# Order of work in a decoder's self attention: statistics, second tokens and mask products moved

**Profiler page.** How to read it: one execution, slowest core, us unless ns; L and a number is a source line. 1 busy time by engine, 2 the same in 40 slices (tenths; PEclk the granted TensorE clock), 3 DMA queues, 4 the chain that set the end, 5 groups by cost and what they waited for, 6 DMA issues and landing times. The chain is left out here.

```text
span 631.3 us, 9696 instructions
## 1 busy us (share of the span) xinstructions
PE 567.0 (90%) x3440; PEld 446.5 (71%) x3440; DVE 387.5 (61%) x916; ACT 291.2 (46%) x660; POOL 296.3 (47%) x290
## 2 busy tenths in 40 slices
PE   2758898998989979999999999999999959989996
PEld 1535575675657668888888888888888839964444
DVE  6563577677676486645766466654757547855662
ACT  3123451632744556645776357653776414133430
POOL 0507734542663446631786138750496310655560
PEclk9978898998988979999999999999999995799899
DMA  8852555465924046512633347141420009188335
GB/s 275 216 196 78 192 216 182 133 215 175 313 93 149 20 126 189 133 34 79 173 83 82 91 143 184 19 76 40 167 68 1 0 11 394 62 186 199 107 107 181
DMA packets 52978, 85.00 MB, mean 135 GB/s; under 512 B 25698, under 2 KB 34612, under 8 KB 52036
## 3 DMA queue, kind: packets, MB, share of 16 engines
q1 hardware_dynamic: 49284, 71.10, 35.7%
q0 software_dynamic: 2656, 11.91, 8.3%
q10 hardware_dynamic: 992, 1.38, 0.7%
HBM read 63.20 MB, written 30.09 MB: 148 GB/s over the span
## 5 line engine op out<-in xcount | busy, mean ns | idle before, releaser
L1448 POOL TENSOR_TENSOR xprob<-xprob,erec 128x375 f32<-128x375 f32 x112 | 90.3, 813 | 136.1 <-DVE erec L1227 135.8
L915 ACT ACTIVATE xprob<-s_ps,nmax 128x375 f32<-128x375 f32 x112 | 64.3, 575 | 59.7 <-DVE nmax L1222 56.9
L1222 DVE TENSOR_REDUCE nmax<-s_ps 128x1 f32<-128x375 f32 x112 | 59.6, 538 | 0.0
L59 PE MATMUL k_ps<-ow,ctx_hl 128*112 128x512 f32 x128 | 52.5, 410 | 2.8 <-DVE ctx_hl L1217 2.1
L1441 POOL TENSOR_TENSOR prob<-prob,rec 112x1792 f32<-112x1792 f32 x8 | 25.5, 3186 | 54.7 <-DVE rec L1163 54.7
L1217 DVE TENSOR_TENSOR ctx_hl<-k_ps,ctx_hl 128x448 fp32r<-128x448 f32 x32 | 20.0, 625 | 50.6 <-ACT ctx_hl L910 50.6
L61 PE MATMUL k_ps<-ow,ctx_hl 128*112 128x512 f32 x128 | 50.4, 394 | 0.0
L60 PE MATMUL k_ps<-ow,ctx_hl 128*112 128x512 f32 x128 | 50.2, 392 | 0.0
L1197 DVE TENSOR_TENSOR pt_hl<-f_ps,pt_hl 125x512 fp32r<-125x512 f32 (+1 forms) x67 | 41.7, 623 | 11.1 <-ACT pt_hl L887 10.0
L59 PE MATMUL s_ps<-kvt,qt_hl 128*128 128x376 f32 x112 | 44.9, 401 | 2.0 <-ACT xprob L915 1.0
L887 ACT CAST pt_hl<-f_ps 125x512 fp32r<-125x512 f32 (+1 forms) x67 | 35.7, 534 | 14.0 <-PE f_ps L645 13.7
(11 more groups left out here) (243 smaller groups left out, 1532.5 us busy)
## 6 DMA issues: line engine op xcount, KB each, us to landing
ow_raw<-ow_dram SPq DMA_DIRECT2D x16, 512.0 KB, 3.5
w<-w_dram SPq DMA_DIRECT2D x6, 1024.0 KB, 10.1
raw_b<-in_raw SPq DMA_DIRECT2D x8, 640.0 KB, 4.9
raw_m<-in_raw SPq DMA_DIRECT2D x8, 576.0 KB, 4.9
raw_q<-in_raw SPq DMA_DIRECT2D x8, 512.0 KB, 6.4
ow_dram<-bw_sb SPq DMA_DIRECT2D x8, 512.0 KB, 5.6
qw_raw<-aw_dram SPq DMA_DIRECT2D x16, 256.0 KB, 3.2
w_dram<-in_w POOLq DMA_DIRECT2D x8, 512.0 KB, 5.5
```

The source lines that it names most:

```text
L59: pe.matmul(out, a_hl[0], b_hl[0], start=start, stop=False, skip_group_check=True)
L915: act.activation(xprob[z][:, 0:L], s_bank(n, k)[:, 0:L], ACT.Exp, bias=nmax[:, z:z + 1], accum_out=esum[:, z:z + 1]).then_inc(xexp_done, 1)
L1222: dve.tensor_reduce(nmax[:, z:z + 1], s_bank(n, k)[:, 0:L], X, ALU.max, negate=True).then_inc(xmax_done, 1)
L1448: pool.tensor_tensor(xprob[z][:, 0:L], xprob[z][:, 0:L], erec[:, z:z + 1].broadcast_to([128, L]), ALU.mult).then_inc(xp_ready, 1)
```

**Timings so far.**

| | before |
|---|---|
| median of three runs | 631.06 us |
| profiled execution, own time | 633.17 us |
| its span in the trace | 631.3 us |
| granted TensorE clock, mean | 0.945 |
| PE busy | 567.0 us (90%) |
| DVE (VectorE) busy | 387.5 us (61%) |
| ACT (ScalarE) busy | 291.2 us (46%) |
| POOL (GpSimd) busy | 296.3 us (47%) |

**Task.**

```python
x = x + attn(layernorm(x))               # 16 heads of 32, 4 groups, rope, causal mask
x = x + xattn(layernorm(x), ctx_512)     # cross attention to 375 context rows, 16 heads
x = x + ffn(layernorm(x))                # 8 experts, top 2, and a shared one
# in attn:
scores = einsum('bkgtd,bksd->bkgts', Qg, K) * scale
scores = where(causal, scores, finfo.min)
out = einsum('bkgts,bksd->bkgtd', softmax(scores), V) @ Wp.T
# in xattn four weights act on the query side one after the other
# (Wq, w_kc_q, W_qr, and W_kr on the other side), and w_kc_kv, Wo on the output side
```

**Modification.** Three orders are changed; no instruction is added or removed.

- Round 0 on VectorE: the copy of the folded weight (m_sb) comes ahead of the first norm's statistics of the later images. These are cut in two: images 2 and 3 behind that copy, images 4 to 7 behind the first sums.
- The second tokens (turn_x2 on TensorE, x2_part_low on VectorE) come behind the scores and the shift of a round's second image, and no longer ahead of them.
- The four mask products of the scores go in the order of banks 3, 2, 1, 0, and each waits only for what frees its own bank.

```diff
             def scores(i, q):
                 b = 2 * i + q
-                pe.wait_ge(a_ready, b + 1)
-                pe.wait_ge(kvt_low, b + 1)
-                pe.wait_ge(b_copied, 2 * b + 2)
                 if b == 0:
                     pe.wait_ge(setup, 2)
-                for j in range(PER):
+                pe.wait_ge(at_copied, b + 1)
+                for j in reversed(range(PER)):
+                    if j == 2:
+                        pe.wait_ge(b_copied, 2 * b + 2)
+                    if j == 1:
+                        pe.wait_ge(kvt_low, b + 1)
+                    if j == 0:
+                        pe.wait_ge(a_ready, b + 1)
                     pe.matmul(s_ps[0:T, j, 0:HT], ident_bf[:, :], mask_bf[:, :, :].rearrange("p g k -> p (g k)"),
                               start=True, stop=False, skip_group_check=True)
                 pe.wait_ge(qkt_copied, 2 * b + 2)
@@ TensorE, round
                 query_weight(p + 1)
                 turn_context(p + 1)
+                turn_query_weight(p + 1)
+                scores(i, 1)
                 if i:
                     turn_x2(i, 0)
                     turn_x2(i, 1)
-                turn_query_weight(p + 1)
-                scores(i, 1)
             turn_probs(ROUNDS, 0)
@@ VectorE, round
                 rope(i, 1)
+                copy_scores_weight(p)
                 if i == 0:
-                    first_stats(2, B)
-                copy_scores_weight(p)
+                    first_stats(2, 4)
...
                 sums(i, 0)
+                if i == 0:
+                    first_stats(4, B)
                 if i:
                     add(i, 0)
                 copy_scores_weight(p + 1)
...
                 copy_query_weight(p + 1)
+                shift(i, 1)
                 if i:
                     x2_part_low(i, 0)
                     x2_part_low(i, 1)
-                shift(i, 1)
                 if more:
                     sums(i, 1)
```

**Forecast.** The ends of the waits in self attention, not the 90% busy TensorE, were taken to set the pace; 631.1 - 4.5 - 4 + 1.5 = 624.1 us, forecast 624, range 619 to 630.

**Outcome.** The kernel now needs 1.4% more time.

The changed kernel takes 641.01 us (median of 10 runs, 638.63 to 643.91), the kernel before 633.26 us in the same comparison: a ratio of 1.014, 95% interval 1.011 to 1.017. By the ratio it is slower by about 9 us, by the two medians by 7.8 us, where 7 us less were forecast. (The ratios come with the comparisons and differ a little from the quotient of the medians.)

A forecast was written before the change was run, and what follows sets the result against it.

The forecast's parts named there:

- the two gains that were forecast together: Self attention: -4.5 us from the early m_sb copy in round 0 and -4 us from the mask products' new order.
- The second tokens in rounds 1 and 2: Second images of rounds 1 and 2: later turning only exchanges a wait for x2n for one for aw_sb.
- Behind round 3: After round 3: probabilities' turning 5.4 us later, last scores about 2.6 us sooner; net +2.5 us, perhaps 1 regained later.
- Round 0: Early m_sb copy: 5.2 us at first scores; four images' statistics behind first sums give 0.5 to 1 us back: -4.5.
- The mask products: Head of the scores: three of four begin early, up to 1.1 us in seven further scores, half counted: -4 us.
- The strongest way to the other side: Four statistics delay the next rope, the whole 5.4 us at the end stay, masks bring nothing: 638 us.

**Why the prediction was wrong.**

The main cause of the 1.4% is that the second tokens (the normed x2n, turned by TensorE for cross attention) are turned later: that alone costs about 10.8 us. The second cause is the statistics' second piece on VectorE. The mask products' new order is a gain, about as large as the two gains that were forecast together (8.5 us), but smaller than the two losses. The steps from one kernel to the next, in us; the ratios are taken of 632.5 us, and the trace column compares the starts of x2's last turning in one trace of each kernel:

| added to what stands above | ratio to the kernel before | step by the ratio | step in the traces |
|---|---|---|---|
| the mask products' order alone | 0.9867 | -8.4 | -8.9 |
| the statistics' two changes | 0.9970 | +6.5 | +4.3 |
| the second tokens' order in rounds 1 and 2 | 1.0027 | +3.6 | +5.6 |
| the same behind round 3 | 1.0140 | +7.1 | +5.2 |

The two columns agree to about 2 us, and no single step is known better than that.

**The second tokens in rounds 1 and 2: forecast nothing, measured about +4 to +6 us.** It was said that the later turning only exchanges one wait for another. The turning (1.06 us) used to stand hidden in TensorE's wait for VectorE, which copies aw_sb only behind norm and rope. Taken out, it left a bare wait of 2.37 us, and from 107 to 111 us the granted clock was 0.50, against 1.00 with the turning back in its place: the scores took 1.85 us instead of 1.05, the turning itself 1.75, and it now stood where nothing hid it. Filling the wait with twelve needless mask products in each of rounds 1 to 3 brought the clock to 1.00 there and took about 6 us off the changed kernel, though TensorE did more. Against the kernel with the turning in its old place, the filled one still loses about 0.7 us a round: so much the place alone costs. The clock cost 2.7 us in round 1 and 1.5 in round 2. The Trainium skill (TensorE: Matmul & The Clock Gate, section "HAM oscillation — how this bites in real kernels") describes such a loss, from an array that is left idle between bursts and goes on at 1.2 GHz. These traces show the same loss behind 2.37 us, a shorter wait than the 3 to 5 us of that section's example.

**Behind round 3: forecast +2.5 us, of which 1 us was to come back; measured about +5 to +7.** The step named the right wait: the turning of the probabilities needs the second tokens' low parts, which now stand behind the shift. It had that start 5.4 us later, less 2.6 for earlier last scores, which is 2.8 and not 2.5. The start was 4.8 us later (197.9 against 193.1 us). The 2.6 us did come within round 3's second half (14.3 us from its folded weight to the last scores, 17.0 before), but the rounds ahead had lost 2.7, so the last scores started when they had before. Missing from the sum was the price of the wait itself: after 3.66 us idle the granted clock was 0.56 from 198 to 203 us, and the start of x2's last turning was 6.3 us late. Nothing came back. With round 3's second tokens alone in their old place the kernel took 634.86 us against 641.01.

**Round 0: forecast -4.5 us, measured about +4 to +6.5.** The first half was right in kind: m_sb was copied at 28.15 us and the first scores started 4.4 us sooner, for 5.2 forecast. But they ran at a granted clock of 0.50, behind a wait of 4.06 us for VectorE, and took 1.85 us where they had taken 1.05; at the next folded weight 3.6 us were left. The step that failed is that the other four images' statistics take about 6 us, hidden behind TensorE's 5 us of projections. Cut off from the others they need their own chain of fourteen small operations, and they took 14.8 us (47.65 to 62.46); TensorE then waited 10.13 us for m_sb, and the second scores started 5.4 us later than before. Eleven of the fourteen small operations stood until a GpSimd operation ended: one on 112x4 numbers took 3.10 us beside a normalisation of 3.17 us, and 0.16 us when that normalisation was cut. The operations of 0.17 us were read from a stretch where GpSimd stood still from 32.2 us on, while the new place lies beside 4.6 us of wp_hl, two rotations and a normalisation. The Trainium skill (SBUF — State Buffer, section "Who interferes with whom") states that VectorE and GpSimd share one pair of ports as an exclusive lock that is held for a whole instruction; the ends at 58.15 and 58.13 us agree with it. The split also bought little: with all statistics in one piece behind the early copy the first scores started only 0.7 us later, and the kernel took 634.66 us instead of 641.01. With the GpSimd operations beside the second piece cut it took 635.92.

**The mask products: forecast -4 us, measured about -8.** This term was mis-sized, and most of its worth has another reason. Three of four products do begin in the wait for aw_sb, which gave about 0.6 us in round 1's second half; but they also broke up the wait, so that the clock stayed at 1.00 where it had been 0.50 in the kernel before, and that gave about 2.6 us more. Alone, this part is a gain of 1.3% (625.40 us), and it was spent elsewhere in the changed kernel.

**The strongest way to the other side** was put at 638 us, with four statistics delaying a rope, the full price at the end and masks that bring nothing. The first two came in kind, the third did not: the masks gave about 8 us. That its number lies near the 641 us measured is luck, as it leaves out the clock as well. Slower by over 1% was given a chance of 0.07, and the range ended at 630.

Not run were the early copy of m_sb by itself and the best combination that these parts suggest (the mask products' new order, all statistics in one piece behind the early copy, the second tokens in their old place). Its time is open.

**What to carry to other kernels.**

An instruction that fills a wait of TensorE can be worth more than its own time, where the clock falls behind the bare wait; before one is moved out, see what granted clock the stretch behind it has. A chain of small VectorE operations has no fixed length: price it by what GpSimd does at its new place. Of three reorderings made at once one gained 1.3% and two lost more: time each alone.

**What the runs showed of the hardware that was not expected.**

- The granted clock fell behind short waits. In round 1 a wait of 2.37 us (with 1.44 us of work in the 4 us around it) was followed by a stretch at 0.50, and one of 1.73 us in the kernel before likewise (after 1.00 us for x2n; 0.66, then 0.50), while waits of 1.02, 0.76 and 0.20 us in the same place left it at 1.00.
- The length of the wait alone does not tell the price. In round 2 of the changed kernel a wait of 2.38 us ended at 150.7 us, and the granted clock was 0.66 from 150 to 154 us and 0.89 from 154 to 157. In round 3 a wait of 2.07 us for x2n left the clock at 1.00 in the kernel with the masks' order alone, and one of 2.08 us with the second tokens back was followed by 0.58 (183.8 to 185.8 us); that is 1.2 of the 4.3 us between these two traces. One trace of each kernel can't say how often each happens.
- TensorE with 12 more products in a wait finished the round sooner: 114.0 instead of 116.8 us at the next folded weight.
- A VectorE operation on four numbers a partition took up to 3.10 us beside GpSimd, and counted as busy: of 12.7 us more busy time only some 2.4 are the fourteen added operations. The wider passes over x_sb in the same stretch, with one input, kept their 0.60 us (2.41 us for four, beside the 4.60 us GpSimd subtraction).
